# Six edge chunks fetched row by row through SyncE, pulls every 20 chunks, and another cut of the last two node tiles

### What does this kernel compute?

```
def _rgcn_layer(x, W, self_w, b, src, dst, edge_type, num_nodes):
    xW = jnp.einsum('ni,rio->rno', x, W)              # 2500 x 256, 8 relations
    msg = xW[edge_type, src]                          # 42500 edges
    agg = jax.ops.segment_sum(msg, dst, num_segments=num_nodes)
    return agg + x @ self_w + b

h = relu(_rgcn_layer(layernorm(x), W1, self_w1, b1, ...))
x = x + _rgcn_layer(h, W2, self_w2, b2, ...)
xf = layernorm(x)
top 2 of 8 experts, chosen once from mean(xf) @ Wr + br
y = sum over the two of  w_e * (gelu(xf @ W1[e] + b1[e]) @ W2[e] + b2[e])
out = x + (layernorm(y + xf) * gamma + beta)
```

### What does the change do?

Six more chunks of each layer (55, 109, ..., 325) no longer come through GpSimd. SyncE reads the 128 row numbers into registers, 16 at a time, and issues one DMA of 1 KB for each row, into one of two buffers of their own. The pulls come every 20 chunks instead of every 24: 15 chunks a layer in place of 13. So GpSimd issues 312 gathers a layer in place of 320. SyncE also stores layer 1's result, so the stores are put between the row fetches. The last two node tiles are cut as 100 and 96 rows instead of 128 and 68, so that the tile before the last is complete four chunks earlier. The weights of layer 1 are loaded only when the table of layer 1 has landed. Besides these, the first expert matmuls wait for the high half of their weights alone, and the general path and the path for sorted edges change places in the branch.

```diff
-NFULL = N // P
-MLAST = N - NFULL * P
+NFULL = NT - 2
+CUT = N - 96
...
+def start(t):
+    return N if t == NT else CUT if t == NT - 1 else P * t
...
-READY = [max(c for c in range(NCH) if low(c) < P * (t + 1)) for t in range(NT)]
+READY = [max(c for c in range(NCH) if low(c) < start(t + 1)) for t in range(NT)]
...
-PERIOD = 24
-PEC = list(range(28, NCH - 8, PERIOD))
+PERIOD = 20
+PULL_STEPS = PERIOD - 2
+PEC = list(range(PERIOD + 7, NCH - 6, PERIOD))
...
+SPP = 54
+SPC = [SPP * (i + 1) + 1 for i in range((NCH - 2) // SPP)]
+NSP = len(SPC)
+SROWS = 16
+SPB = 2
...
+            eng.wait_ge(lnx_out, 16 * (len(LB) + NT - NFULL))
             load_weights(0)
...
+            def fetch_rows(L, i, r0):
+                k = L * NSP + i
+                if r0 == 0:
+                    if L == 0 and i == 0:
+                        eng.wait_ge(sp_at, 1)
+                    if k >= SPB:
+                        j = k - SPB
+                        eng.wait_ge(chunk_mm, j // NSP * NCH + SPC[j % NSP] + 1)
+                _, row = nc.values_load_multi_w_load_instructions(
+                    sp_src[0:1, i * EC + r0:i * EC + r0 + SROWS], engines=[SP_ENGINE], min_val=0, max_val=(N - 1) * 2 * D,
+                    skip_runtime_bounds_check_because="the sources are rows of the table, for the gathers too")
+                flat = table[L].rearrange("n d -> (n d)")
+                for r in range(SROWS):
+                    eng.dma_start(sp_rows[r0 + r:r0 + r + 1, k % SPB, :], flat[bass.ds(row[r], 2 * D)].rearrange(
+                        "(a d) -> a d", a=1)).then_inc(row_in[k % SPB], 16)
...
+                    for i in range(NSP):
+                        for r0 in range(0, EC, SROWS):
+                            step = SPC[i] - SPP + SPP * r0 / EC
+                            if L == 0:
+                                if i == 0 and r0 == EC // 2:
+                                    eng.wait_ge(w_lo, CONV)
+                                    load_weights(1)
+                                while ENDAT[done] + 6 <= step:
+                                    store_h(done)
+                                    done += 1
+                            fetch_rows(L, i, r0)
...
-                        if c in PEC:
+                        if c in PEC or c in SPC:
                             continue
...
+                            elif c in SPC:
+                                k = L * NSP + SPC.index(c)
+                                eng.wait_ge(row_in[k % SPB], 16 * EC * (k // SPB + 1))
...
-                        for i in range(NPE):
-                            if c in PULLAT[i]:
-                                pull_rows(L, i, at(PULLAT[i], c))
+                        for i in range(NPE):
+                            for b in range(NT):
+                                if PULLAT[i][b] == c:
+                                    pull_rows(L, i, b)
```

More of the change, by code:

```diff
@@ L15 @@
 DVE_ENGINE = mybir.EngineType.DVE
+SP_ENGINE = mybir.EngineType.SP
 P = 128
@@ L70 @@
 FGROUPS = NT // 4
+def start(t):
+    return N if t == NT else CUT if t == NT - 1 else P * t
 def rows_of(t):
-    return P if t < NFULL else MLAST
+    return start(t + 1) - start(t)
 def low(c):
@@ L93 @@
 ENDAT = [s + LIN_PIECES for s in LINAT]
-XFAT = [s + 23 for s in LINAT]
+XFAT = [s + 23 for s in LINAT[:-2]] + [LINAT[-2] + 18, LINAT[-1] + 23]
 STEPS = max(XFAT[-1], CLEARAT[-1]) + 1
@@ L97 @@
 CONV2 = [SPLITAT[3 + i // 3] + 6 + 3 * (i % 3) for i in range(CONV)]
-PERIOD = 24
-PEC = list(range(28, NCH - 8, PERIOD))
+PERIOD = 20
+PULL_STEPS = PERIOD - 2
+PEC = list(range(PERIOD + 7, NCH - 6, PERIOD))
 NPE = len(PEC)
-SRCAT = [c - 25 for c in PEC]
+SRCAT = [c - PULL_STEPS - 6 for c in PEC]
 HOTB = 4
@@ L104 @@
 HOTS = 4
-HOTAT = [[c + 1 + HOTB * j for j in range(HOTN)] for c in SRCAT]
-PULLAT = [[c + 4 + b for b in range(NT)] for c in SRCAT]
-PUTAT = [c - 1 for c in PEC]
+HOTAT = [[c + 1 + 3 * j for j in range(HOTN)] for c in SRCAT]
+PULLAT = [[c + 4 + b * (PULL_STEPS - 1) // (NT - 1) for b in range(NT)] for c in SRCAT]
+PUTAT = [c + 4 + PULL_STEPS for c in SRCAT]
+assert all(c % 4 == 3 for c in SRCAT)
 SHIFT = 1250.0
+SPP = 54
[3 more added lines that the diff above has]
+SPB = 2
 PTR_USES = [sorted([(SELFAT[_t], "self", _t) for _t in range(NT)] + (
@@ L126, in fetched @@
 def fetched(g):
-    return 16 * sum(1 for k in range(g % GR, g + 1, GR) if k % NCH not in PEC)
+    return 16 * sum(1 for k in range(g % GR, g + 1, GR) if k % NCH not in PEC + SPC)
 def general_self_use(L, t):
@@ L173, in program @@
         small = sb("small", [P, 128])
-        base_row = sb("base_row", [1, ROWS * P], I32)
+        lists = sb("lists", [P, max(NSP * EC, ROWS * P)], I32)
+        base_row, sp_src = lists[0:1, 0:ROWS * P], lists[32:33, 0:NSP * EC]
         nodes = sb("nodes", [P, NT])
@@ L187, in program @@
         nodes_i = xh[:, 1, 0:2 * NT].bitcast(I32)
+        sp_rows = sb("sp_rows", [P, SPB, 2 * D], F16)
         gath = [ring[:, i * 2 * D:(i + 1) * 2 * D] for i in range(GR)]
@@ L241, in program @@
         chunk_mm = sem("chunk_mm")
+        sp_src_in = sem("sp_src_in")
+        sp_at = sem("sp_at")
+        row_in = [sem(f"row_in{b}") for b in range(SPB)]
         chunk_add = sem("chunk_add")
@@ L364, in agg_tile @@
         def agg_tile(t, h, m):
-            s = P * (t % RT)
+            s = start(t) % RN
             return agg[:, h, :, s:s + m]
@@ L396, in load_x @@
             eng.dma_start(xs[:, t0:full, :], x[t0 * P:full * P, :].rearrange("(t p) d -> p t d", p=P)).then_inc(x_in[g], 16)
-            if full < t1:
-                eng.dma_start(xs[0:MLAST, NFULL, :], x[NFULL * P:N, :]).then_inc(x_in[g], 16)
+            for t in range(full, t1):
+                eng.dma_start(xs[0:rows_of(t), t, :], x[start(t):start(t + 1), :]).then_inc(x_in[g], 16)
         def x_loaded(eng, g):
-            eng.wait_ge(x_in[g], 16 if XG[g][1] <= NFULL else 32)
+            eng.wait_ge(x_in[g], 16 * (1 + max(XG[g][1] - NFULL, 0)))
         @block.sync
@@ L427, in _ @@
                 eng.dma_start(gb[:, L, :], gB[L].rearrange("(a d) -> a d", a=1)).then_inc(bias_in, 16)
+            first = (SPC[0] - SPP + 1) * EC
+            eng.dma_start(sp_src[0:1, :].rearrange("a (i e) -> a i e", e=EC), src[first:first + SPP * EC * NSP].rearrange(
+                "(a i e) -> a i e", a=1, e=SPP * EC)[:, :, (SPP - 1) * EC:SPP * EC]).then_inc(sp_src_in, 16)
             eng.dma_start(bet, beta.rearrange("(a d) -> a d", a=1).to_broadcast([P, D])).then_inc(ends_in, 16)
@@ L433, in _ @@
                     eng.wait_ge(ln_lo_v, NT - t0)
-                    eng.dma_start(lnx[NFULL * P:N, :], ln_rows[0:MLAST, NFULL, :]).then_inc(lnx_out, 16)
+                    for t in range(NFULL, NT):
+                        eng.dma_start(lnx[start(t):start(t + 1), :], ln_rows[0:rows_of(t), t, :]).then_inc(lnx_out, 16)
                     t1 = NFULL
@@ L443, in load_weights, with store_h @@
                 eng.dma_start(Wraw[:, KT * R:, :], gS[L].rearrange("(h p) o -> p h o", p=P)).then_inc(w_in[L], 16)
+            eng.wait_ge(lnx_out, 16 * (len(LB) + NT - NFULL))
             load_weights(0)
-            eng.wait_ge(w_lo, CONV)
-            load_weights(1)
-            for t in range(NT):
+            def store_h(t):
                 m = rows_of(t)
                 eng.wait_ge(h_lo, t + 1)
-                eng.dma_start(h1[P * t:P * t + m, :], h_rows[0:m, t, :]).then_inc(h_out, 16)
+                eng.dma_start(h1[start(t):start(t + 1), :], h_rows[0:m, t, :]).then_inc(h_out, 16)
@@ new lines, in _ @@
+            eng.wait_ge(edges_ready, 1)
+            bad = eng.value_load(order_bad, min_val=0, max_val=1)
+            with eng.If(bad == 0):
+                for L in range(2):
+                    if L == 0:
+                        eng.wait_ge(lnx_out, 16 * (len(LB) + NT - NFULL))
+                    else:
+                        eng.wait_ge(h_out, 16 * NT)
+                    done = 0
+                    for i in range(NSP):
+                        for r0 in range(0, EC, SROWS):
+                            step = SPC[i] - SPP + SPP * r0 / EC
+                            if L == 0:
+                                if i == 0 and r0 == EC // 2:
[5 more added lines that the diff above has]
+                            fetch_rows(L, i, r0)
+                    if L == 0:
+                        for t in range(done, NT):
+                            store_h(t)
@@ L453, in _ @@
+            with eng.Else():
+                eng.wait_ge(w_lo, CONV)
+                load_weights(1)
+                for t in range(NT):
+                    store_h(t)
             eng.dma_start(WrT, Wr.rearrange("(k p) e -> p k e", p=P)).then_inc(ffn_const_in, 16)
@@ L473, in _ @@
                 eng.wait_ge(o_ready, t + 1)
-                eng.dma_start(out[P * t:P * t + m, :], zrow[t % 4][0:m, :]).then_inc(o_out[t % 4], 16)
+                eng.dma_start(out[start(t):start(t + 1), :], zrow[t % 4][0:m, :]).then_inc(o_out[t % 4], 16)
```

(171 more changed lines are left out.)

### Where does the old version spend its time?

How to read it: one execution, slowest core, us unless ns; L and a number is a source line. 1 busy time by engine, 2 the same in 40 slices (tenths; PEclk the granted TensorE clock), 3 DMA queues, 4 the chain that set the end, 5 groups by cost and what they waited for, 6 DMA issues and landing times.

```text
span 1023.7 us, 18936 instructions
## 1 busy us (share of the span) xinstructions
PE 766.3 (75%) x6427; PEld 510.2 (50%) x6427; DVE 692.2 (68%) x1800; ACT 414.1 (40%) x735; POOL 696.8 (68%) x744
## 2 busy tenths in 40 slices
PE   0067877887788878874887778887878787659996
PEld 0025545555455545553454446555555564526675
DVE  6666657765666566533567677877777776559986
ACT  5244445532443344332234444344344533355540
POOL 4477777777777777735777777777777777038670
PEclk9999878888879788776588889877998888769998
DMA  4645334333433333322333333333333333030001
GB/s 131 216 136 172 113 109 115 113 110 110 118 109 110 112 114 111 112 62 70 103 106 106 104 107 106 104 106 107 104 105 107 105 105 108 13 95 1 21 33 49
DMA packets 50347, 103.32 MB, mean 101 GB/s; under 512 B 11578, under 2 KB 29766, under 8 KB 50246
## 3 DMA queue, kind: packets, MB, share of 16 engines
q0 software_dynamic: 30720, 83.93, 28.5%
q1 hardware_dynamic: 17998, 16.60, 5.1%
q10 hardware_dynamic: 1528, 1.51, 0.5%
HBM read 94.32 MB, written 7.68 MB: 100 GB/s over the span
## 4 chain that ended last, share of the span: by engine, by line
PE 44%; DVE 14%; POOL 13%; DMA 13%; issue 10%; ACT 4%; SPq 1%; DVEq 1%; POOLq 0%; ACTq 0%
PE plin L851 18%; POOL ring L544 13%; DMA ring<-lnx,idx 8%; PE pchunk L883 8%; PE pull L808 5%; DMA ring<-h,idx 3%; DVE agg L1198 3%; PE pchunk L955 3%; PE plin L844 3%; DVE stage L1117 3%; ACT phi L635 2%; DVE hots L1160 2%; PE phi L972 1%; PE pull L972 1%; PE plin L972 1%
## 5 line engine op out<-in xcount | busy, mean ns | idle before, releaser
L544 POOL DMA_INDIRECT ring<-h,idx x320 | 305.4, 954 | 119.8 <-issue 73.1
L883 PE MATMUL pchunk<-onehot,ring 128*128 128x96 f16 x2664 | 251.4, 225 | 180.0 <-DMA ring<-lnx,idx 84.9
L544 POOL DMA_INDIRECT ring<-lnx,idx x320 | 305.3, 954 | 105.4 <-issue 75.6
L1198 DVE TENSOR_TENSOR agg<-agg,pchunk 128x192 f32 x666 | 234.0, 351 | 199.8 <-PE pchunk L883 164.7
L883 PEld LDWEIGHTS pchunk<-onehot,ring 128*128 128x128 f16 x2664 | 180.9, 107 | 296.9 <-DMA ring<-lnx,idx 133.3
L851 PE MATMUL plin<-W,stage 128*128 128x256 f16 (+1 forms) x1920 | 283.6, 291 | 5.8 <-DVE stage L1117 5.8
L851 PEld LDWEIGHTS plin<-W,stage 128*128 128x128 f16 (+1 forms) x1920 | 198.4, 105 | 61.2 <-issue 12.7
L1117 DVE TENSOR_TENSOR stage<-phi,stage 128x512 f16<-128x512 f32 x152 | 104.7, 689 | 62.0 <-ACT phi L635 61.1
L635 ACT ACTIVATE phi<-agg 128x512 f32<-128x512 f32 x152 | 90.0, 592 | 94.1 <-DVE stage L1117 94.1
L808 PE MATMUL pull<-h_rows,hots 128*128 128x512 f16 x260 | 113.8, 438 | 4.3 <-DVE hots L1160 4.2
L808 PE MATMUL pull<-ln_rows,hots 128*128 128x512 f16 x260 | 114.3, 440 | 0.5 <-DVE hots L1160 0.5
(11 more groups left out here) (173 smaller groups left out, 710.0 us busy)
## 6 DMA issues: line engine op xcount, KB each, us to landing
ring<-lnx,idx POOLq DMA_INDIRECT x320
ring<-h,idx POOLq DMA_INDIRECT x320
turned<-in_L_gnn_W SPq DMA_DIRECT2D x2, 2048.0 KB, 9.8
h<-h_rows SPq DMA_DIRECT2D x19, 128.0 KB
out_rows<-ring SPq DMA_DIRECT2D x19, 128.0 KB, 1.7
lnx<-ln_rows SPq DMA_DIRECT2D x2, 1024.0 KB
xs<-in_x ACTq DMA_DIRECT2D x2, 512.0 KB, 5.0
xs<-in_x SPq DMA_DIRECT2D x2, 512.0 KB, 9.0
```

The lines of the kernel that those rows point to most:

```text
L544: eng.indirect_dma_start(out=gath[g % GR], out_offset=None, in_=table[L][:, :], in_offset=bass.IndirectOffsetOnAxis(ap=idx[:, c:c + 1], ax ...
L883: ins = eng.matmul(pchunk[g % SR][:, h * SC:(h + 1) * SC], gath[s][:, part * D + h * P:part * D + (h + 1) * P], hot, start=(part == 0), st ...
L1198: eng.tensor_tensor(to, to, pchunk[g % SR][:, 0:KT * SC].rearrange("p (h r n) -> p h r n", h=KT, r=R), ALU.add).then_inc(chunk_add, 1)
```

### How fast was the old version?

| | |
|---|---|
| Time, median of 3 runs | 1024.46 us (1023.96 to 1025.23) |
| The profiled execution's own time | 1025.51 us |
| Its span (first to last instruction) | 1023.7 us |
| TensorE busy, share of the span | 766.3 us, 75% |
| GpSimd | 696.8 us, 68% |
| VectorE | 692.2 us, 68% |
| ScalarE | 414.1 us, 40% |
| Mean granted clock of TensorE | 0.857 |

### What did the forecast say?

GpSimd's gathers were taken to set the pace while chunks run, with TensorE following. 20 for fewer gathers - 5 for idle time + 7 for the cut + 1 for the table = 23 us, so 1001.5 us, range 992 to 1014.

### Did it help?

Change in run time: -1.4%.

The changed kernel took 1010.15 us (median of 4 runs, 1007.15 to 1013.04) against 1024.21 us before, now also a median of 4 runs: a ratio of 0.9861, 95% interval 0.9831 to 0.9891, so 14 us won where 23 were forecast. The profiled execution took 1010.66 us, with a span of 1008.7 us and a mean granted clock of 0.896.

What follows compares the result with a forecast made beforehand.

Steps and rivals of the forecast that it cites:

- fewer gathers: GpSimd in both layers: 8 gathers fewer a layer, 16 times 1.26 us, take 20 us off the path.
- idle time of TensorE that would be missing where it is needed: TensorE's waits for gathered rows, about 69 us a layer: they shrink, some missing where needed; 5 us taken off the gain.
- the new cut of the last tiles: Layer ends: most of the first of the last two tiles' products lies between the last chunks; 3.5 us each, 7 in all.
- the earlier table: Start of layer 1: holding the weights back until the table has landed may bring the first gather 1 us forward.
- Two more pulled chunks a layer: TensorE in each layer: 40 more matmuls of 423 ns, 17 us at the most, fit in about 69 us of waiting.
- SyncE keeps up: SyncE's row fetches: 768 rows a layer at 0.39 us are 300 us, fitting in a layer's 400 us.
- The danger: SyncE not keeping up: at 0.6 us a row, TensorE waits some 60 us a layer, about 1120 us; chance of slower 0.10.
- the experts stay: Experts' part after the two layers: its time was forecast to stay as it is.

### Why the forecast had the right sign and a gain too large

The forecast was 20 us for fewer gathers, less 5 us for idle time of TensorE that would be missing where it is needed, 7 us for the new cut of the last tiles and 1 us for the earlier table: 23 us, 1001.5 us. The measured gain is 14 us, 1010.15 us, inside the range of 992 to 1014.

- **GpSimd's gathers set the pace, so eight fewer end each layer's gathers 10 us sooner.** Right: from the first to the last gather the layers took 391.40 and 391.52 us in place of 401.60 and 401.64.
- **The cut of the last tiles is worth 7 us.** The mechanism was right and the size too small: with the cut alone (and the late weights and split expert wait that go with the change) the kernel took 1013.47 us, and the stretches behind the last gathers of the two layers were shorter by 5.4 and 5.9 us.
- **Two more pulled chunks a layer fit into TensorE's idle time, for 5 us.** This is the step that failed: they save four gathers, 5 us, and in the end lost 10, so their cost was about 15. With the pulls every 24 chunks as before, and all the rest of the change kept, the kernel took 1000.29 us, 10 us less than with pulls every 20. The pulled chunks were priced as 17 us of TensorE's idle time a layer; their ten one-hots of 0.684 us a layer on VectorE were not counted at all. Which of the two weighs more was not separated.
- **The idle time that would be missing was looked for on TensorE alone.** TensorE and VectorE work through the chunks in step, with three PSUM buffers between them. Some 370 us into layer 2's gathers they were 15 chunks behind them where they had been 7 behind, so the gathers that came sooner were not worked off sooner. With seven small VectorE instructions left out in each of 18 tiles of layer 2, the changed kernel took 1000.80 us; with the same left out of the kernel before, nothing changed (ratio 0.9998). So VectorE was not on the path before the change and is on it after.
- **SyncE keeps up, since 768 rows at 0.39 us are 300 us.** Wrong for layer 1. A row took 0.41 us to issue, and with the register loads, the stores of the tiles and the weights between them 0.51 us, 389.6 us in all. TensorE stood 7.33 us in front of SyncE's last chunk, 325, with gathered chunks ready behind it. With that chunk given back to GpSimd, at the cost of one gather a layer, the kernel took 1005.73 us. The danger was named as the way to a slower kernel, priced at 60 us a layer, and left out of the sum at its real size. With the pulls every 24 chunks the same wait was 2.22 us.
- **The gains were added up as if nothing else could hold the ends.** Fewer gathers and the cut together offered 20.3 + 11.3 = 31.6 us. In the changed kernel the stretch behind the last gather was 25.21 us in layer 1, where the cut alone has 18.11, and 30.43 us in layer 2, where it has 21.18: 7.1 and 9.3 us were given back. That leaves 15.2 us; with 0.25 us won before the first gather and 0.5 us lost in the experts' part it is the 15.0 us by which the span fell.
- **The table lands 1 us sooner, and the experts stay.** The first gather came at 43.45 in place of 43.70 us, which shows nothing: in the other kernels with the change it came between 43.13 and 43.71. The experts' part took 126.7 in place of 126.2 us.

The forecast of 1001.5 us was a sum of terms that missed on both sides: the cut won more than its 7 us, and the pulls lost where they were counted as a gain. That the time still fell into the range is in part luck.

The main cause of the outcome in one sentence: the gathers of both layers ended 10 us sooner and the tails could have been 11 us shorter, but 7 us went to SyncE's late last chunk in layer 1 and 9 us to layer 2, where the extra pulls put TensorE and VectorE 15 chunks behind the gathers; with the pulls as before most of both came back, and the kernel took 1000.29 us.

The Trainium skill, Perfetto Trace Analysis, section DMA Optimizations, says that balancing DMAs over the engines that can issue them may help when descriptor generation is the limit. The runs agree so far as the issuing engine has time: with the same pulls and the same cut, six chunks a layer moved from GpSimd to SyncE brought 1013.47 us down to 1000.29; with the denser pulls, and SyncE late in layer 1, the sixth of these chunks cost more than it saved.

### What carries over to other kernels?

When the engine that sets the pace is relieved, look at how far the consumers lag behind it, by counting what was issued and what was worked off in one window: a lag that grows towards the ring's depth says that the gain ends there. Work moved off the bottleneck is not free on the engines that take it over, so price it on each of them (here the one-hots on VectorE, and the register loads on SyncE). A change of several parts can hide one that costs: here the cut (10.8 us) and SyncE's chunks (13 us) add up, and the denser pulls took 10 us back. Take each part out of the whole before the sum is believed.

### What was not expected of the hardware?

- A DMA of 1 KB to one partition, with its address from a register, took SyncE 0.41 us to issue in a row of 16 (6.57 us), and the record of one shows 228 ns; with its share of register loads (1.23 us for 16 of them), tile stores and weights it was 0.48 to 0.51 us a row.
- GpSimd's gathers kept their pace of 1.26 us to within the digits of the trace while SyncE sent 768 small DMAs a layer beside them.
- Seven instructions of about 0.2 us on single columns, in 18 tiles, were worth 9.3 us of the whole once VectorE was on the path, and less than can be measured when it was not.
